# A two-layer attention and expert kernel: the list of steps arranged anew from end to end

## Chip, cores, metric

Eight cores of one Trainium2 chip run the same program, each on its own 128 tokens of the output. The metric is the device time of the slowest core, in microseconds. Each core has TensorE (PE in the profile), VectorE (DVE), ScalarE (ACT), GpSimd (POOL) and SyncE (SP, which here only issues DMAs).

## The reference, cut

Two batches of 512 tokens of width 128, 16 heads of width 8, a context of 77 tokens, 8 experts with 512 hidden units of which two count per token.

```python
# layer 0
q = _ln(latents, sa_ln_g, sa_ln_b)
x = latents + _mha(q, q, sa_in_w, sa_in_b, sa_out_w, sa_out_b)
qc = _ln(x, ca_q_ln_g, ca_q_ln_b)
kv = _ln(tokens, ca_kv_ln_g, ca_kv_ln_b)
x = x + _mha(qc, kv, ca_in_w, ca_in_b, ca_out_w, ca_out_b)
x = _fuse_moe(x, moe_ln_g, ...)      # x + sum of two gated experts: gelu(h @ w1 + b1) @ w2 + b2
# layer 1
x = _layernorm(x + _attn(x, x, x, ..., True), ln1_g, ln1_b)      # causal
x = _layernorm(x + _attn(x, encoder_output, encoder_output, ..., False), ln2_g, ln2_b)
x = _layernorm(x + _moe(x, router_w, router_b, e_w1, e_b1, e_w2, e_b2), ln3_g, ln3_b)
```

_mha and _attn are softmax(q k / sqrt(8)) v over 16 heads, with projections before and after.

## The kernel before

Each core holds one batch's 512 tokens (its own 128 first, four tiles of 128) and computes layer 0 for all of them, since layer 1's self-attention needs them as keys, and layer 1 for its own 128 alone. Nothing is exchanged between cores. Attentions are numbered 0 (self, layer 0), 1 (cross, layer 0), 2 (self, layer 1) and 3 (cross, layer 1). Layer 0 goes in two halves of 256 tokens (h), and heads in four groups of four, two groups at a time (gp), so that an item of attention is (a, h, gp).

The order is not that of the code: the string ORDER (lines 92 to 126) lists some 400 steps, each with a name and indices, *n meaning n times. plan() (line 129) turns it into PLAN, and every engine's program is a loop over PLAN in which it does its own part of each step that concerns it, with waits on semaphores. No engine passes one of its steps before the step ahead of it is issued. The steps that matter here:

- norma, normb, normc: a layer norm on VectorE: statistics (L858, L861), an inverse root in eleven small linked steps for a half of the tokens (L870 to L879), the scaling (L882). turn transposes on TensorE (L551) and ScalarE writes the result out (L496).
- kproj, qproj, ckproj: projections on TensorE. ScalarE writes a rounded high part (L477), VectorE the rest (L893); the three high-part buffers are reused. For attention 0, SP then moves K into its place with four DMAs (L346), when both token halves of a head-group pair are done; ScalarE has zeroed that place at the start (L463). For attention 2, VectorE writes a qproj in eight steps of 32 partitions. For ckproj POOL then makes four masked copies, kc_m (L441).
- max: scores on TensorE (L635, L644, L645, L649) into a bank, and a row maximum on VectorE (L936, L941). mcols (L953 to L958) makes columns of them, mt transposes these (L658) and VectorE adds them to q (L967).
- unit: scores again (L681, L697) into one of two wide PSUM buffers, and the exponential on ScalarE (L520) into a ring of six buffers P. av: the product with V (L727). oev (ScalarE, L538), otr (L735, then VectorE's division, L977 and L983), aturn (L551, L501) and oproj (L748, VectorE's addition, L990) follow. vproj and cvproj make V (L612, L620, L927).
- route, rsoft, rgate, gturn, gbias: the router on VectorE, with an exponential on ScalarE (L544) for rsoft and rgate.
- fc1: an expert's first product, in layer 0 from split weights with three passes (L797 to L799), in layer 1 with one (L801), and ScalarE's Gelu (L530). fc2: the second product (L812) and VectorE's weighted addition (L1064).
- wsplit e: SP loads an expert's weights (L355, L356), POOL splits the first matrix (L452 a cast, L454 a subtraction). wload: SP loads an expert of layer 1 when layer 0's last use of that place is written (L366). watt: SP loads an attention's weights. resid: POOL adds the output bias to x (L416 and on). maskr and qzero are POOL's too.

All results in RING_KINDS (line 88) but the first four in EARLY share three PSUM banks in turn, in the order of the list (L153): TensorE waits, in front of step n of that ring, until step n - 3 has been read out.

```python
            for s in PLAN:
                if s in RING or s in EARLY:
                    bank = bank_of(s)
                    bank_written = signals(s)[0]
                    if s in RING and RING[s] >= BANKS:
                        pe.wait_ge(done[RING[s] % BANKS], RING[s] // BANKS)
```

Of the kernel before, what the change touches and what calls it, by code (L numbers as in the profile page):

```python
# [80 lines left out]
def consumer(s):  # L81
# [16 lines left out]
    mt 0 0 1; unit 0 0 0; max 0 1 0 *2; av 0 0 0; max 0 1 0; unit 0 0 1; max 0 1 1; max 0 1 0; unit 0 0 1; max 0 1 0;
    max 0 1 1; unit 0 0 1; max 0 1 0; av 0 0 0; max 0 1 0; oev 0 0 0; max 0 1 0; unit 0 0 1; max 0 1 1; unit 0 0 1;
    mcols 0 1 0; max 0 1 1; av 0 0 1; max 0 1 1 *2; unit 0 0 1; mt 0 1 0; max 0 1 1; unit 0 0 1; max 0 1 1;  # L100
    unit 0 0 1; max 0 1 1; av 0 0 1; max 0 1 1; unit 0 1 0 *2; max 0 1 1 *3; av 0 0 1; max 0 1 1; unit 0 1 0;
    max 0 1 1 *2; unit 0 1 0; otr 0 0 0; mcols 0 1 1; av 0 0 1; oev 0 0 1; unit 0 1 0 *2; wsplit; otr 0 0 1;
# [1068 lines left out]
```

## Time and profile before

| | |
|---|---|
| median of 3 runs | 264.2 us (264.12 to 265.61) |
| profiled execution, its own time | 265.4 us |
| span of its slowest core (3), first to last instruction | 263.3 us |
| spans of the eight cores | 257.9 to 263.3 us |
| busy in the span | PE 221.4 us, DVE 160.6, ACT 137.1, POOL 37.7 |

Busy time of PE is from modelled ends of pipelined matmuls, and overlapping ones count once. The granted clock is a share of 2.4 GHz. In a timeline row stand the start in us from the span's start, the busy time of the merged instructions, engine, line, operation, tiles written and read, the count, and in brackets how long the engine was idle before it and what released it.

### The profile page before, as it was taken

The page shows a single profiled execution, that of the slowest core. Times are in us where ns is not written, and L with a number is a line of the kernel's source. Part 1 is how long each engine was busy: PE and PEld are TensorE (multiplying, and loading weights), DVE is VectorE, ACT ScalarE, POOL GpSimd, SP SyncE. Part 2 cuts the span into 40 slices and gives each one's busy share as a digit, 9 for nine tenths or more (in the row PEclk, how much of TensorE's full clock was granted, in tenths as well). Part 3 has the DMA queues.
Part 4 walks back from the last instruction along what each step waited for, and adds up shares of the span by engine and source line. Part 5 has one row for each costly group of instructions (what it writes and reads, how often), then busy time and mean ns, then how long its engine had stood idle before and what let it go on. Part 6 is the DMA issues. An engine that isn't in the chain of part 4 may idle for free. (4 is left out here: it accounts for less than half of the span.)

```text
span 263.3 us, 4677 instructions; the slowest of 8 cores (257.9 to 263.3 us)
## 1 busy us (share of the span) xinstructions
PE 221.4 (84%) x1691; PEld 178.0 (68%) x1691; DVE 160.6 (61%) x520; ACT 137.1 (52%) x249; POOL 37.7 (14%) x63
## 2 busy tenths in 40 slices
...
GB/s 146 273 61 125 197 157 174 146 2 1 2 0 2 2 33 69 0 2 1 102 0 4 80 159 74 230 20 80 1 2 0 2 0 0 0 0 5 0 0 10
DMA packets 7390, 14.26 MB, mean 54 GB/s; under 512 B 883, under 2 KB 1736, under 8 KB 7368
## 3 DMA queue, kind: packets, MB, share of 16 engines
...
q14 instruction: 9, 0.07, 0.1%
HBM read 12.86 MB, written 0.07 MB: 49 GB/s over the span
## 5 line engine op out<-in xcount | busy, mean ns | idle before, releaser
L520 ACT ACTIVATE P<-ps_sc 128x1024 f32<-128x1024 f32 (+2 forms) x46 | 43.6, 986 | 36.8 <-PE ps_sc L697 36.5
L936 DVE TENSOR_REDUCE m_raw<-ps_ring 128x1 f32<-128x512 f32 (+1 forms) x96 | 52.3, 594 | 6.3 <-PE ps_ring L635 3.4
L530 ACT ACTIVATE P<-ps_sc,cols 128x256 f32<-128x256 f32 (+1 forms) x96 | 33.6, 448 | 24.0 <-PE ps_sc L799 20.6
L812 PE MATMUL ps_ring<-w,P 128*128 128x128 f32 x320 | 38.2, 275 | 0.0
L812 PEld LDWEIGHTS ps_ring<-w,P 128*128 128x128 f32 x320 | 36.9, 192 | 0.2
L635 PE MATMUL ps_ring<-k_m,q 128*128 128x512 f32 x64 | 28.6, 541 | 3.2 <-DMA k_m<-k_st 2.7
L1064 DVE SCALAR_TENSOR_TENSOR x<-ps_ring,comb,x 128x128 f32<-128x128 f32 x39 | 12.2, 347 | 28.9 <-PE ps_ring L812 27.3
L477 ACT ACTIVATE hi_part<-ps_ring,cols 128x256 fp32r<-128x256 f32 (+2 forms) x40 | 17.9, 523 | 19.5 <-PE ps_ring L595 9.8
L635 PEld LDWEIGHTS ps_ring<-k_m,q 128*128 128x128 f32 x64 | 13.4, 226 | 13.2 <-DVE m_raw L936 6.8
L727 PE MATMUL ps_o<-P,v_aug 128*32 128x256 f32 (+1 forms) x384 | 21.5, 349 | 0.2 <-ACT P L520 0.2
L697 PEld LDWEIGHTS ps_sc<-q,k_m 128*128 128x128 f32 x128 | 18.8, 196 | 3.8 <-ACT P L520 1.3
L697 PE MATMUL ps_sc<-q,k_m 128*128 128x256 f32 x128 | 21.4, 297 | 0.0
L797 PE MATMUL ps_sc<-mT_hi,w_hi 128*128 128x256 f32 x64 | 19.9, 310 | 0.0
L798 PE MATMUL ps_sc<-mT_lo,w_hi 128*128 128x256 f32 x64 | 18.7, 292 | 0.0
L799 PE MATMUL ps_sc<-mT_hi,w_lo 128*128 128x256 f32 x64 | 18.6, 291 | 0.0
L441 POOL TENSOR_SCALAR kc_m<-kc,cols 128x312 fp32r<-128x312 f32 x8 | 8.4, 1066 | 56.6 <-DVE kc L893 56.6
L727 PEld LDWEIGHTS ps_o<-P,v_aug 128*32 128x32 f32 x384 | 9.9, 109 | 7.5 <-issue 2.5
L644 PE MATMUL ps_ring<-mask_r,ident_r 128*128 128x256 f32 x32 | 11.2, 367 | 3.1 <-DVE k_m L893 2.4
L893 DVE SCALAR_TENSOR_TENSOR q<-ps_ring,cols,hi_part 128x256 fp32r<-128x256 f32 (+1 forms) x18 | 7.3, 449 | 10.4 <-ACT hi_part L477 10.0
L798 PEld LDWEIGHTS ps_sc<-mT_lo,w_hi 128*128 128x128 f32 x64 | 12.8, 200 | 0.1
L797 PEld LDWEIGHTS ps_sc<-mT_hi,w_hi 128*128 128x128 f32 x64 | 12.7, 199 | 0.1
L799 PEld LDWEIGHTS ps_sc<-mT_hi,w_lo 128*128 128x128 f32 x64 | 12.8, 199 | 0.0
...
## 6 DMA issues: line engine op xcount, KB each, us to landing
...
```

Of the source, the lines that this page charges most:

```text
L477: ins = act.activation(hi_part[i % HI_PARTS][:, c:c + w], bank[:, c:c + w], ACT.Identity, bias=col(bias + low[0]), scale=col(low[1]))
L520: act.activation(P[t % PRING][0:p, :, 0:w], ps_sc[t % 2][0:p, :, 0:w], ACT.Exp, scale=float(HD) ** -0.5, **hidden_keys).then_inc(wide_done, 1)
L530: ins = act.activation(dst, src, ACT.Gelu, bias=col(COL_B1 + (L * E + e) * NC + c))
L635: pe.matmul(bank[:, :], q[a][:, 2 * gp + g, q0 + t * 128:q0 + (t + 1) * 128], k_m[:, 2 * gp + g, j, :], start=True, stop=True).then_inc(ba ...
L697: ins = pe.matmul(sc[0:p, jj, i * nq:(i + 1) * nq], keys, q[a][:, g, qs], start=True, stop=True)
L727: ins = pe.matmul(ps_o[R * j:R * (j + 1), 0:nq], vals, pr, start=g == 0 and kb == 0, stop=g == 1 and kb == last)
L797: pe.matmul(dst, w_hi[e][:, m], mT_hi[:, n], start=True, stop=False)
L798: pe.matmul(dst, w_hi[e][:, m], mT_lo[:, n], start=False, stop=False)
L799: ins = pe.matmul(dst, w_lo[e][:, m], mT_hi[:, n], start=False, stop=True)
L812: ins = pe.matmul(bank[:, i * 128:(i + 1) * 128], hidden(P[t % PRING], L, c)[:, i * 128:(i + 1) * 128], w, start=c == 0, stop=c == NC - 1)
L936: dve.tensor_reduce(m_raw[i % 2][:, t, g, j:j + 1], bank[:, 0:S if a == 0 else S // HALVES], AX.X, ALU.max).then_inc(bank_done, 1)
L1064: ins = dve.scalar_tensor_tensor(x[:, t, :], bank[:, i * 128:(i + 1) * 128], comb[:, t, e:e + 1], onto[:, t, :], ALU.mult, ALU.add)
```

## The change

The string ORDER is replaced by another that lists the same 406 steps in another order, and ITEMS, formerly written out, is read from the list (it comes out the same). Nothing else differs. Core of the diff; lines that begin with a minus are the old list's, those with a plus the new one's.

Start, down to the first units:

```diff
-    resid 0 0; resid 0 1; norma sa; normb sa; norma ctx; normc sa; turn sa; normb ctx; normc ctx; kproj 0 1 0;
-    turn ctx; kproj 0 0 0; qproj 0 1 0; kproj 0 1 1; maskr; qproj 0 0 0; ckproj 0; vproj 0; kproj 0 0 1; qproj 0 0 1;
-    qproj 0 1 1; max 0 0 1 *6; max 0 0 0 *16; max 0 0 1; mcols 0 0 0; max 0 0 1; mt 0 0 0; max 0 1 0 *2; unit 0 0 0;
+    norma sa; normb sa; normc sa; turn sa; maskr; norma ctx; normb ctx; kproj 0 0 0; kproj 0 0 1; qproj 0 1 1;
+    normc ctx; qproj 0 0 0; qproj 0 1 0; wsplit; kproj 0 1 0; qproj 0 0 1; kproj 0 1 1; max 0 0 0 *3; resid 0 0;
+    turn ctx1; max 0 0 0 *3; wsplit; max 0 0 0 *3; vproj 0; max 0 0 0 *2; turn ctx; max 0 0 0 *5; max 0 0 1;
+    mcols 0 0 0; max 0 0 1 *2; mt 0 0 0; wsplit; max 0 0 1; max 0 1 0; max 0 0 1; unit 0 0 0 *2; max 0 0 1 *3;
...
+    mt 0 0 1; av 0 0 0; max 0 1 0 *2; ckproj 0; unit 0 0 1 *2; av 0 0 0; max 0 1 0; max 0 1 1; unit 0 0 1;
```

End of the first attention and the second:

```diff
-    unit 0 1 1; qzero; max 1 0 0 *2; mcols 1 0 0; av 0 1 1; max 1 0 1 *2; av 0 1 1; oev 0 1 1; max 1 0 1 *2;
-    otr 0 1 1; mt 1 0 0; resid 1 0; mcols 1 0 1; aturn 0 1; cvproj 0; mt 1 0 1; oproj 0 1; watt 2; unit 1 0 0 *2;
-    unit 1 0 1; av 1 0 0; oev 1 0 0; unit 1 0 1; norma caq 1; normb caq 1; normc caq 1; turn caq 1; otr 1 0 0;
-    qproj 1 1 0; qproj 1 1 1; av 1 0 1; oev 1 0 1; otr 1 0 1; max 1 1 1; max 1 1 0 *4; max 1 1 1; aturn 1 0;
-    mcols 1 1 0; max 1 1 1 *2; mt 1 1 0; oproj 1 0; resid 1 1; mcols 1 1 1; norma moe 0; unit 1 1 0; mt 1 1 1;
-    unit 1 1 0; unit 1 1 1 *2; av 1 1 0; oev 1 1 0; normb moe 0; normc moe 0; turn moe 0; turn ctx1; otr 1 1 0;
-    av 1 1 1; oev 1 1 1; otr 1 1 1; route 0 0; fc1 0 0; rgate 0 0; aturn 1 1; fc1 0 0 *2; oproj 1 1; norma moe 1;
+    av 0 1 1; max 1 0 1; otr 0 1 0; max 1 0 1; unit 0 1 1 *2; max 1 0 0 *2; av 0 1 1; mcols 1 0 0; max 1 0 1 *2;
+    av 0 1 1; mt 1 0 0; oev 0 1 1; otr 0 1 1; mcols 1 0 1; aturn 0 1; mt 1 0 1; oproj 0 1; qzero; norma caq 1;
+    unit 1 0 0; normb caq 1; normc caq 1; unit 1 0 0; unit 1 0 1 *2; av 1 0 0; oev 1 0 0; turn caq 1; otr 1 0 0;
+    qproj 1 1 0; qproj 1 1 1; av 1 0 1; max 1 1 0; oev 1 0 1; max 1 1 0; resid 1 0; otr 1 0 1; max 1 1 1;
+    max 1 1 0 *2; max 1 1 1; resid 1 1; aturn 1 0; mcols 1 1 0; max 1 1 1 *2; mt 1 1 0; mcols 1 1 1; oproj 1 0;
+    wsplit; norma moe 0; unit 1 1 0; mt 1 1 1; unit 1 1 0; normb moe 0; normc moe 0; unit 1 1 1 *2; av 1 1 0;
+    oev 1 1 0; turn moe 0; av 1 1 1; oev 1 1 1; otr 1 1 0; otr 1 1 1; fc1 0 0 *2; aturn 1 1; route 0 0; rgate 0 0;
```

In the new list that wsplit is number 6 of 0 to 7; number 7 stands behind normc moe 1. In the old one all eight stand ahead of qzero. Layer 0's second half of experts, and layer 1's self-attention:

```diff
-    resid 2 0; turn x1 0; fc2 0 1; qproj 2 0 1; kproj 2 1 0; fc1 0 1; kproj 2 0 0; fc1 0 1; max 2 0 1; gturn 0 1;
-    fc1 0 1; max 2 0 1; qproj 2 0 0; fc1 0 1; fc2 0 1 *3; max 2 0 0; fc2 0 1; max 2 0 0 *2; fc1 0 1; max 2 0 0;
-    fc2 0 1 *2; gbias 0 1; wload; max 2 0 1; wload *3; max 2 0 1; turn x1 1; max 2 0 0 *2; kproj 2 0 1;
-    max 2 0 0 *10; max 2 0 1; mcols 2 0 0; max 2 0 1; mt 2 0 0; kproj 2 1 1; max 2 0 1 *2; unit 2 0 0 *2;
-    max 2 0 1 *6; wload *3; max 2 0 1 *2; mcols 2 0 1; cvproj 1; unit 2 0 0 *2; mt 2 0 1; vproj 2; ckproj 1;
+    fc2 0 0; wload; fc2 0 0 *2; fc1 0 1; turn x1 0; fc1 0 1; fc2 0 1; gturn 0 1; kproj 2 0 0; kproj 2 1 0; wload;
+    fc1 0 1; qproj 2 0 0; qproj 2 0 1; fc1 0 1 *2; fc2 0 1; max 2 0 0; fc2 0 1; max 2 0 1; resid 2 0; fc1 0 1;
+    max 2 0 0 *2; fc2 0 1; max 2 0 1; fc2 0 1; max 2 0 1 *2; fc1 0 1; max 2 0 0; gbias 0 1; fc2 0 1; max 2 0 0;
+    fc2 0 1; wload; max 2 0 1; fc2 0 1; max 2 0 0 *2; turn x1 1; max 2 0 0; max 2 0 1 *2; kproj 2 0 1; max 2 0 1;
+    kproj 2 1 1; max 2 0 0 *2; max 2 0 1; max 2 0 0; wload; max 2 0 1; max 2 0 0 *5; max 2 0 1; mcols 2 0 0;
+    max 2 0 1 *2; mt 2 0 0; vproj 2; max 2 0 1; unit 2 0 0; max 2 0 1 *2; unit 2 0 0; mcols 2 0 1; unit 2 0 0;
+    mt 2 0 1; av 2 0 0; unit 2 0 0; unit 2 0 1 *2; av 2 0 0; oev 2 0 0; unit 2 0 1 *2; watt 3; otr 2 0 0; ckproj 1;
+    av 2 0 1 *2; oev 2 0 1; otr 2 0 1; aturn 2 0; oproj 2 0; norma ln1; normb ln1; wload; normc ln1; cvproj 1;
```

Layer 1's cross-attention and experts:

```diff
-    otr 2 0 1; aturn 2 0; oproj 2 0; norma ln1; normb ln1; normc ln1; resid 3 0; turn ln1; qproj 3 0 0; max 3 0 0 *2;
-    mcols 3 0 0; mt 3 0 0; qproj 3 0 1; unit 3 0 0 *2; max 3 0 1 *2; mcols 3 0 1; av 3 0 0; oev 3 0 0; mt 3 0 1;
-    unit 3 0 1 *2; av 3 0 1; oev 3 0 1; otr 3 0 0; otr 3 0 1; aturn 3 0; oproj 3 0; norma ln2; normb ln2; normc ln2;
-    resid 4 0; turn ln2; route 1 0; rsoft 1 0; fc1 1 0 *2; rgate 1 0; fc1 1 0 *2; fc2 1 0 *2; fc1 1 0 *2; fc2 1 0;
-    fc1 1 0; gturn 1 0; fc2 1 0 *2; gbias 1 0; fc1 1 0; fc2 1 0 *3; norma ln3; normb ln3; final
+    turn ln1; qproj 3 0 0; wload; qproj 3 0 1; max 3 0 0 *2; mcols 3 0 0; max 3 0 1 *2; mt 3 0 0; unit 3 0 0;
+    mcols 3 0 1; mt 3 0 1; unit 3 0 0; unit 3 0 1; wload; unit 3 0 1; av 3 0 0; oev 3 0 0; av 3 0 1; otr 3 0 0;
+    oev 3 0 1; resid 3 0; otr 3 0 1; aturn 3 0; oproj 3 0; norma ln2; normb ln2; normc ln2; turn ln2; route 1 0;
+    rsoft 1 0; fc1 1 0; resid 4 0; fc1 1 0 *3; rgate 1 0; fc2 1 0 *2; fc1 1 0; fc2 1 0; fc1 1 0; fc2 1 0; gturn 1 0;
+    fc2 1 0; wload; fc1 1 0 *2; fc2 1 0 *2; gbias 1 0; fc2 1 0; norma ln3; normb ln3; final
```

## Rows read from the trace of the kernel before

**Rows 1.** Windows, five stretches of core 3 (busy us and count by engine, then clock, DMA)
```profile
42.30:92.60 50.30, 50.30 (x464) 35.21 (x463) 38.51 (x87) 35.16 (x41) 9.94 (x10) 0.98 0.10 33
92.60:119.70 27.10, 22.21 (x163) 14.60 (x164) 19.35 (x79) 14.66 (x24) 1.45 (x2) 0.94 0.09 25
119.70:182.30 62.60, 62.06 (x509) 60.68 (x508) 30.27 (x120) 35.90 (x85) 1.19 (x2) 0.97 0.24 79
182.30:212.00 29.70, 24.54 (x233) 19.29 (x233) 18.62 (x62) 14.10 (x21) 4.20 (x4) 0.94 0.01 1
212.00:238.40 26.40, 12.22 (x72) 8.39 (x72) 10.91 (x44) 5.43 (x13) 1.81 (x4) 0.50 0.00 1
```

**Rows 2.** Timeline, start to first unit (start us, length us, engine, line, tiles)
```profile
19.98 6.21 SPq L346 DMA_DIRECT2D k_m<-k_st  x8
...
25.43 3.68 DVE L936 TENSOR_REDUCE m_raw<-ps_ring 128x1 f32<-128x512 f32 x6
...
39.97 0.50 DVE L957 TENSOR_SCALAR m_cols<-m_raw 128x16 fp32r<-128x16 f32 x1
...
42.34 1.22 PE L697 MATMUL ps_sc<-q,k_m 128*128 128x256 f32 x4
```

**Rows 3.** Timeline of TensorE, a maximum ahead of an av, and ckproj
```profile
18.23 1.01 PE L603 MATMUL ps_ring<-ctxT,watt 128*128 128x78 f32 x8
...
61.17 0.40 PE L635 MATMUL ps_ring<-k_m,q 128*128 128x512 f32 x1
...
61.49 1.07 PE L727 MATMUL ps_o<-P,v_aug 128*32 128x256 f32 x16
```

**Rows 4.** Timeline, mcols 1 0 0 and 1 0 1 on VectorE beside POOL
```profile
90.85 0.78 DVE L957 TENSOR_SCALAR m_cols<-m_raw 128x16 fp32r<-128x16 f32 x1
...
91.56 0.74 POOL L416 TENSOR_TENSOR res<-x,rows 128x256 f32<-128x256 f32 x1
...
91.67 0.67 DVE L958 SCALAR_TENSOR_TENSOR m_cols<-m_raw,m_cols 128x16 fp32r<-128x16 f32 x1
...
92.26 1.62 DVE L941 TENSOR_REDUCE m_raw<-ps_ring 128x4 f32<-128x308 f32 x4
...
94.95 0.17 DVE L957 TENSOR_SCALAR m_cols<-m_raw 128x16 fp32r<-128x16 f32 x1
```

**Rows 5.** Timeline of POOL, the last wsplit and kc_m of layer 1
```profile
51.06 1.28 POOL L454 TENSOR_TENSOR w_lo<-w_raw,w_hi 128x512 fp32r<-128x512 f32 x1
...
204.58 4.20 POOL L441 TENSOR_SCALAR kc_m<-kc,cols 128x312 fp32r<-128x312 f32 x4 [50.29 <-DVE kc L893]
```

**Rows 6.** Timeline, two fc2 with an fc1 between, a qproj split, a wait
```profile
151.16 1.95 PE L812 MATMUL ps_ring<-w,P 128*128 128x128 f32 x16
...
154.38 1.95 PE L812 MATMUL ps_ring<-w,P 128*128 128x128 f32 x16
...
168.14 2.88 DVE L893 SCALAR_TENSOR_TENSOR k_m<-ps_ring,cols,hi_part 32x128 fp32r<-32x128 f32 x8 [1.69 <-ACT hi_part L477]
...
186.91 0.36 PE L644 MATMUL ps_ring<-mask_r,ident_r 128*128 128x256 f32 x1 [2.08 <-DVE k_m L893]
```

**Rows 7.** Windows of core 3, clock while maxima run
```profile
30.00:40.00 10.00, 9.70 (x17) 4.32 (x15) 10.00 (x18) 0.00 (x0) 5.79 (x7) 0.50 0.55 181
...
188.00:189.00 1.00, 1.00 (x5) 1.00 (x6) 0.91 (x3) 0.00 (x0) 0.00 (x0) 0.54 0.00 0
```

**Rows 8.** Timeline of VectorE, maxima between two units of item 2 0 0
```profile
196.18 2.80 DVE L936 TENSOR_REDUCE m_raw<-ps_ring 128x1 f32<-128x256 f32 x8 [0.35 <-PE ps_ring L645]
```

**Rows 9.** Timeline of layer 1's cross-attention, both qproj and the last oev
```profile
216.35 1.19 PE L595 MATMUL ps_ring<-qcT,watt 128*128 128x128 f32 x4 [0.64 <-ACT qcT L496]
...
221.60 1.18 PE L595 MATMUL ps_ring<-qcT,watt 128*128 128x128 f32 x4
...
230.75 0.28 ACT L538 ACTIVATE o_sb<-ps_o 128x128 f32<-128x128 f32 x1 [1.28 <-PE ps_o L727]
```

**Rows 10.** Timeline of TensorE, its wait in the last experts
```profile
247.85 2.16 PE L801 MATMUL ps_sc<-mT,w 128*128 128x128 f32 x16 [1.05 <-ACT P L530]
```

More of the change, by code:

```diff
@@ L59, in q_tiles @@
     return HT if a < 2 else 1
-ITEMS = [(0, 0, 0), (0, 0, 1), (0, 1, 0), (0, 1, 1), (1, 0, 0), (1, 0, 1), (1, 1, 0), (1, 1, 1),
-         (2, 0, 0), (2, 0, 1), (3, 0, 0), (3, 0, 1)]
-ITEM = {it: i for i, it in enumerate(ITEMS)}
 def n_max(a):
@@ L98 @@
[L98 to L102, printed above, removed]
@@ L103 @@
-    av 0 1 0; aturn 0 0; mt 0 1 1; unit 0 1 0 *2; wsplit; oproj 0 0; norma caq 0; normb caq 0; wsplit *2; av 0 1 0;
-    unit 0 1 1 *2; av 0 1 0; unit 0 1 1; av 0 1 0; oev 0 1 0; wsplit *2; unit 0 1 1; normc caq 0; turn caq 0;
-    unit 0 1 1; otr 0 1 0; av 0 1 1; qproj 1 0 0; qproj 1 0 1; unit 0 1 1 *2; av 0 1 1; max 1 0 0 *2; wsplit *2;
-    unit 0 1 1; qzero; max 1 0 0 *2; mcols 1 0 0; av 0 1 1; max 1 0 1 *2; av 0 1 1; oev 0 1 1; max 1 0 1 *2;
-    otr 0 1 1; mt 1 0 0; resid 1 0; mcols 1 0 1; aturn 0 1; cvproj 0; mt 1 0 1; oproj 0 1; watt 2; unit 1 0 0 *2;
```

18 lines of the change are left out of this document (13 added, 5 removed).

## Prediction, made blind

> **What bounds the kernel now.** I read the stretches first, then the order of instructions inside each, then the chain that ended last. The reader should see in the table of stretches [rows 1] that there is no single bound. In the first self-attention (42.3 to 92.6) TensorE is busy for 50.30 of 50.30 us, in the experts of layer 0 (119.7 to 182.3) for 62.06 of 62.60, at clocks of 0.98 and 0.97. In the second attention (92.6 to 119.7) it has gaps, in layer 1's self-attention (182.3 to 212) too, and in layer 1's cross-attention (212 to 238.4) it works 12.22 of 26.40 us at half clock: there a chain from engine to engine sets the time. So a new order pays in three ways: work is put into gaps, a chain loses a step that stood in its way, or, in the two full stretches, TensorE gets less to do or fewer waits. Every engine goes through its own extract of one list in order, and all small PSUM results share a ring of three banks: a step in the wrong place blocks what follows it on its engine, and, through the ring, on TensorE.
>
> **The change, stretch by stretch.** The two lists hold the same 406 steps, so no instruction is added or saved, and ScalarE changes between its exponential and its Gelu as often as before (nine times). All terms are against the profiled execution (265.4 us, 2.1 us of it outside the span of 263.3); the median of the runs shown is 264.2, so I apply the difference to that.
>
> *Start and first attention.* Today the K projections of head groups 2 and 3 come first, their transfers start at 19.98, the first row maximum stands at 25.43, and the maxima are taken 23 deep (7 of item 0 0 1, 16 of 0 0 0) before the first mcols at 39.97, 0.63 us each; the first score unit starts at 42.34 [rows 2]. The new list puts both K projections of groups 0 and 1 first, which I count as 2 us for the first maximum (two projections fewer in front of the transfers), and needs only 17 maxima before mcols: 23.5 + 17 x 0.63, some 0.9 for vproj, which now stands among them, gives 35.1. From there to the first unit I leave 2.7 instead of 2.4, for three maxima more: 37.8, so 4.5 us sooner. But behind it TensorE is full, and what was not done before the first unit must be done now: 22 maxima stand before it instead of 26, four more at 0.32; ckproj 0 has moved in, 1.01; two maxima of item 1 0 1 and cvproj 0 come before the last av, an estimated 0.7 [rows 3]. 4.5 - 1.3 - 1.0 - 0.7 leaves 1.5; VectorE, which the maxima fill just as far, could eat all of it, and the end of TensorE's early idling at half clock could give 3.5. I take **-2.0** (bounds -3.5 to 0), above the 1.5 because the half clock also ends sooner.
>
> *Second attention.* Two of the four maxima of item 1 0 1 and cvproj no longer stand between the last av and oproj 0 1, 0.41 each on VectorE (1.62 for four, [rows 4]), and turn caq 1 meets a freer ScalarE: -1.3 (bounds -2.0 to 0). Against it stands POOL. Today POOL is through with every wsplit at 52.3 [rows 5]; now wsplit 6 follows resid 1 1, so its cast and its subtraction, the latter 1.28 us long, run beside normb caq 1, eleven small VectorE steps on which everything waits. What that costs is shown by mcols 1 0 0: its first step took 0.78 us instead of the 0.17 of the next mcols, and its second took 0.67 and ended at 92.3, when POOL's addition ended [rows 4]. VectorE stood still until POOL's instruction was over. So I charge the length of the two POOL instructions less what overlaps anyway, +1.5 (bounds 0 to 1.9). Stretch: **+0.2**.
>
> The Trainium skill, "SBUF — State Buffer", section "Who interferes with whom", makes this a rule: VectorE and GpSimd share one port pair as an exclusive lock, and a VectorE instruction with two SBUF inputs, or one in a two-port mode, blocks fully against GpSimd reads. The trace agrees in the two steps that it shows (0.78 and 0.67 us). By the rule every step of normb is exposed and bn_stats is not, which speaks against the new places of wsplit 6 and ckproj 1: 1.5 and 1.0 us; without it neither would cost anything and the sum would be lower by 2.5.
>
> *Experts of layer 0.* TensorE is full, so only what it does and waits for counts. turn ctx1 has left the stretch before it (-0.2), four more maxima of layer 1 stand in front of turn x1 1 (12 for 8, +0.9 in an estimate of 0.23 each, done in shadow today), and the two waits it now has, about 0.3, may go. New is a wait. The list has kproj 2 0 0, kproj 2 1 0, fc1, qproj 2 0 0, qproj 2 0 1, two fc1, fc2, one max, fc2. On VectorE one qproj of this attention costs eight steps of 32 partitions, 2.88 us [rows 6]; today the two lie some eight us apart. In the new list they follow two K splits (1.8) and each other, so the second is written out about 11.2 us after kproj 2 0 0 starts on TensorE: 5.4 until ScalarE has made its first high part, behind the two K parts and a Gelu, and 2 x 2.88. The fc2 that comes four ring steps later needs that very bank. TensorE gets there after its projections and one fc1 (3.8) and then two fc1, one fc2 and the max: an fc1 with an fc2 takes 3.22 (151.16 to 154.38, [rows 6]), so 4.8 and 0.3: at 8.8. It waits **2.4 to 2.6 us**, with nothing behind it that may pass. After the nearest wait in the trace, 2.08 us in front of 186.91 [rows 6], the granted clock was 0.54 in the us from 188 [rows 7], practically the 1.2 GHz level. Here TensorE is full, so half of any such time is lost. I count on 3.2 us at that level, as an estimate between none and the ten of [rows 7]: 0 to 1.6 for a short fall; the row is near, I take 1.6. Stretch: -0.2 + 0.9 - 0.3 + 2.5 + 1.6 = **+4.5** (bounds 0 to 6).
>
> *Layer 1's self-attention.* Today eight maxima (2.80 us on VectorE, [rows 8]) stand between the second and the third unit, and kproj 2 1 1 waits behind mt 2 0 0. The new list projects both halves of K at once and mixes the rest among the units, while four fewer maxima are left. The first exponential comes 1 us later, but then ScalarE runs its eight almost without a gap: I count otr 2 0 1 1.6 us sooner. **-1.6** (bounds -3 to 0). ckproj 1 goes behind unit 2 0 1, so its kc_m on POOL, 4.20 us from 204.58 today, beside an idle VectorE [rows 5], now runs into norm ln1: by the price above up to 2 us, less because bn_stats and the first steps pass, **+1.0** (0 to 2).
>
> *Layer 1's cross-attention.* Pure chain. Today qproj 3 0 1 stands behind mt 3 0 0 and starts at 221.60, 5.25 us after qproj 3 0 0 at 216.35; the last oev is at 230.75, 14.4 after it [rows 9]. In the new list it follows at once, and the two halves go through maxima, mcols, mt and units side by side. VectorE's steps then interleave and av 3 0 0 waits for all four units; I count the last oev 12.0 us after qproj 3 0 0. **-2.4** (bounds -3.5 to -1). cvproj 1 falls into the wait for the turn and is free; if POOL's kc_m came 4.9 us later still, the first maximum would wait for it.
>
> *Last experts.* Today rgate stands behind two fc1: two table changes of ScalarE fall between the Gelus that TensorE needs, and it waits 1.05 us at 247.85 [rows 10] and has smaller gaps. Behind four fc1, the changes lie beside fc1 and two fc2 that are ready. From there TensorE runs through: **-1.7** (bounds -2 to -0.5).
>
> Sum: -2.0 + 0.2 + 4.5 - 1.6 + 1.0 - 2.4 - 1.7 = **-2.0 us**. 263.3 becomes a span of 261.3, the median 264.2 becomes 262.2.
>
> SP's queue: watt 3 falls behind four wload, each of which waits for an fc1 of the second half; it is issued near 165, ckproj 1 wants it near 205. wsplit 0 goes between the two sets of K transfers; the second set is wanted only 10 us later. The last wload is written last in the list, but SP waits for nothing but its semaphores. All free; without that cover a 5 us transfer would be seen.
>
> **Rivals.** *The clock holds, or the wait is not there* (a shorter ScalarE queue would let the first split start sooner). For it: shorter waits in the second attention, with clock 0.94 on the mean [rows 1], cost little. Against: 2.88 us twice is firm. Clock alone: 264.2 - 3.6 = 260.6; without the wait too 258.1. Chance 0.25, faster.
>
> *POOL costs nothing*: the small steps find gaps, or operands of two or four elements pass. For it: only two steps are seen held, none of a norm. Against: both of these are. 262.2 - 2.5 = 259.7. Chance 0.12.
>
> *The clock does not come back.* From 30 to 40 us TensorE is granted 0.50 throughout, although it counts as busy for 9.70 of 10 us [rows 7]. Place: the expert stretch behind the wait, with some 17 us of full-rate work left. Each us at half clock costs half, and the forecast holds 3.2 of them. At ten, as in that row, 265.6, slower than now; at all 17 us of work, 269.1. It decides from 4 us more (the gain is gone), and from 9.2 more the kernel is over 1% slower. Against: the maxima of that row leave TensorE partly unused, fc1 and fc2 don't. Chance 0.13.
>
> *The first attention gives nothing*, since two engines are full there: 264.2, chance 0.10.
>
> **How the numbers follow.** The forecast has 0.40, with an own range of 260.8 to 263.8. Within 1% (261.6 to 266.8, about what a measurement of this kernel can tell) lie 0.36 of it, 0.02 of the second rival, 0.03 of the third and 0.07 of the last: 0.48. Faster: 0.04 + 0.25 + 0.10 = 0.39. Slower: 0.10 + 0.03 = 0.13. The range goes down to the first rival without its wait and up to the third at ten us: 258.0 to 265.3.
>
> **What would show it.** The first unit near 38 us; TensorE idle for 2.5 us before the third fc2 of the second half in layer 0, released by VectorE's split, and a low clock behind it; normb caq 1 stretched beside w_lo, normb ln1 beside kc_m; the last oev of the cross-attention about 12 us after its first qproj; no wait of 1 us in the last experts. I am wrong if the first unit comes sooner and the end of the first attention doesn't, if TensorE runs through the projections of layer 1, or if normb keeps its length beside POOL.

## The result, and the profile after

The changed kernel takes 262.75 us (median of 20 runs) where the kernel before takes 264.38 (20 runs): ratio 0.9937, 95% interval 0.9918 to 0.9956, so 1.7 us faster. The forecast was 262.2 us, and a change of less than 1%. The profiled execution has a span of 261.4 us on its slowest core (263.3 before) and of 260.7 on core 3, whose rows are shown, as before.

The sum came out near, but its terms did not all. The table sets each against the same marks in both profiles (end of the last av of the first attention, start of the first fc1, start of turn x1 1, end of the last av of item 2 0 1, starts of qproj 3 0 0 and of the first fc1 of layer 1, end of the span); the last column is the mean of all eight cores.

| stretch | forecast | core 3 | eight cores |
|---|---|---|---|
| start and first attention | -2.0 | +0.04 | +0.47 |
| second attention | +0.2 | +0.06 | +0.32 |
| experts of layer 0 | +4.5 | +3.25 | +3.91 |
| self-attention of layer 1 | -1.6 | -2.66 | -2.35 |
| norm ln1 beside kc_m | +1.0 | +0.46 | +0.43 |
| cross-attention of layer 1 | -2.4 | -2.78 | -2.78 |
| last experts | -1.7 | -0.99 | -1.06 |
| sum | -2.0 | -2.62 | -1.06 |

Windows of core 3 after, by the same stretches as [rows 1] (busy us and count of PE, PEld, DVE, ACT, POOL, then granted clock, DMA share, GB/s); they are cut at the steps of the table, and the fifth takes norm ln1 and the cross-attention together:

```profile
38.95:92.60 53.65, 53.45 (x479) 37.11 (x477) 42.07 (x101) 35.95 (x45) 10.26 (x10) 0.98 0.07 22
92.60:119.82 27.22, 22.01 (x155) 14.78 (x155) 19.78 (x73) 14.30 (x23) 3.53 (x5) 0.87 0.08 25
119.82:185.63 65.81, 63.13 (x519) 61.96 (x519) 31.57 (x124) 36.02 (x85) 2.79 (x4) 0.97 0.25 75
185.63:210.01 24.38, 21.63 (x219) 16.27 (x219) 14.75 (x47) 13.43 (x19) 0.00 (x0) 1.00 0.01 1
210.01:237.17 27.16, 14.11 (x80) 9.62 (x80) 12.50 (x55) 6.29 (x16) 6.00 (x8) 0.59 0.00 0
```

The first attention grew from 50.30 to 53.65 us, and TensorE counts as busy throughout in both. Its start, in the timeline (answers to [rows 2]):

```profile
17.47 2.60 SPq L349 DMA_DIRECT2D k_m<-k_st  x4
...
23.18 1.88 DVE L939 TENSOR_REDUCE m_raw<-ps_ring 128x1 f32<-128x512 f32 x3
...
30.00 0.88 DVE L930 TENSOR_TENSOR v_aug<-ps_ring,rows 128x128 f32<-128x128 f32 x4 [0.97 <-PE ps_ring L615]
...
35.67 0.62 DVE L960 TENSOR_SCALAR m_cols<-m_raw 128x16 fp32r<-128x16 f32 x1
...
38.95 1.91 PE L700 MATMUL ps_sc<-q,k_m 128*128 128x256 f32 x8
```

The first maximum comes 2.25 us sooner, the first unit 3.4 instead of the 4.5 forecast: VectorE waits 0.97 us for vproj, and from mcols to the unit it takes 3.28 us, not 2.7.

Norm caq 1 on VectorE beside POOL's wsplit 6:

```profile
97.91 0.61 POOL L455 CAST w_hi<-w_raw 128x512 fp32r<-128x512 f32 x1
97.99 0.55 DVE L873 TENSOR_SCALAR rstd<-mv 128x2 f32<-128x2 f32 x1
98.57 0.17 DVE L874 TENSOR_SCALAR rstd<-rstd 128x2 int32<-128x2 int32 x1
98.59 1.28 POOL L457 TENSOR_TENSOR w_lo<-w_raw,w_hi 128x512 fp32r<-128x512 f32 x1
98.78 1.11 DVE L880 TENSOR_TENSOR rstd<-rstd 128x2 f32<-128x2 f32 x1
99.92 0.16 DVE L881 TENSOR_TENSOR rstd<-rstd 128x2 f32<-128x2 f32 x1
```

Two steps end where POOL's instruction ends, 0.55 and 1.11 us instead of 0.17 and 0.16: 1.3 us. And the new wait in the experts of layer 0 (both qproj splits on VectorE, the fc2 on TensorE), with the clock behind it:

```profile
160.65 5.80 DVE L896 SCALAR_TENSOR_TENSOR k_m<-ps_ring,cols,hi_part 32x128 fp32r<-32x128 f32 x16 [1.74 <-issue]
...
166.50 3.08 PE L815 MATMUL ps_ring<-w,P 128*128 128x128 f32 x16 [2.40 <-DVE k_m L896]
```

```profile
166.00:168.00 2.00, 1.50 (x10) 1.50 (x11) 1.37 (x5) 0.00 (x0) 0.00 (x0) 0.83 0.89 285
168.00:170.00 2.00, 2.00 (x11) 2.00 (x11) 0.38 (x2) 0.00 (x0) 0.00 (x0) 0.50 0.28 108
170.00:172.00 2.00, 2.00 (x17) 2.00 (x16) 0.56 (x2) 0.16 (x1) 0.00 (x0) 0.82 0.00 0
```

The wait is the forecast one in place, releaser and length: 2.40 us, and the clock goes to 0.50 for some 3 us of a stretch that stood at 1.00.

### The profile page after: what moved, and what is told of

It is laid out like the page before. It is cut to its first block and busy times, and to the rows that moved or that the text cites. A ratio compares the mean times of both kernels' runs of the same rounds, so it can differ in the third digit from the quotient of the medians.

```text
span 261.4 us, 4678 instructions; the slowest of 8 cores (258.4 to 261.4 us)
## 1 busy us (share of the span) xinstructions
PE 220.9 (85%) x1691; PEld 176.9 (68%) x1691; DVE 161.0 (62%) x520; ACT 136.7 (52%) x249; POOL 37.7 (14%) x63
## 5 line engine op out<-in xcount | busy, mean ns | idle before, releaser
L815 PE MATMUL ps_ring<-w,P 128*128 128x128 f32 x320 | 41.0, 283 | 2.4 <-DVE k_m L896 2.4
L815 PEld LDWEIGHTS ps_ring<-w,P 128*128 128x128 f32 x320 | 38.9, 199 | 2.9 <-DVE k_m L896 2.6
L638 PEld LDWEIGHTS ps_ring<-k_m,q 128*128 128x128 f32 x64 | 12.6, 210 | 13.6 <-DVE m_raw L939 7.1
L800 PE MATMUL ps_sc<-mT_hi,w_hi 128*128 128x256 f32 x64 | 18.9, 295 | 0.1
L801 PE MATMUL ps_sc<-mT_lo,w_hi 128*128 128x256 f32 x64 | 18.1, 282 | 0.0
L800 PEld LDWEIGHTS ps_sc<-mT_hi,w_hi 128*128 128x128 f32 x64 | 12.1, 189 | 0.3 <-issue 0.3
L896 DVE SCALAR_TENSOR_TENSOR k_m<-ps_ring,cols,hi_part 32x128 fp32r<-32x128 f32 (+1 forms) x24 | 9.1, 391 | 5.3 <-ACT hi_part L480 3.3
L801 PEld LDWEIGHTS ps_sc<-mT_lo,w_hi 128*128 128x128 f32 x64 | 12.1, 189 | 0.0
L802 PEld LDWEIGHTS ps_sc<-mT_hi,w_lo 128*128 128x128 f32 x64 | 12.1, 189 | 0.0
```

What stands on the lines that cost most here:

```text
L638: pe.matmul(bank[:, :], q[a][:, 2 * gp + g, q0 + t * 128:q0 + (t + 1) * 128], k_m[:, 2 * gp + g, j, :], start=True, stop=True).then_inc(ba ...
L800: pe.matmul(dst, w_hi[e][:, m], mT_hi[:, n], start=True, stop=False)
L801: pe.matmul(dst, w_hi[e][:, m], mT_lo[:, n], start=False, stop=False)
L802: ins = pe.matmul(dst, w_lo[e][:, m], mT_hi[:, n], start=False, stop=True)
L815: ins = pe.matmul(bank[:, i * 128:(i + 1) * 128], hidden(P[t % PRING], L, c)[:, i * 128:(i + 1) * 128], w, start=c == 0, stop=c == NC - 1)
L896: return dve.scalar_tensor_tensor(dst, bank[r, c:c + w], cols[r, bias:bias + 1], hi_part[i % HI_PARTS][r, c:c + w].bitcast(f32), ALU.add, ...
```

## The experiments

Twelve kernels, each with a profile and five rounds beside the kernel before. Ratios are to the kernel before, whose changed version stands at 0.9937. Stretches are means over eight cores; those that an edit doesn't touch repeat within some 0.4 us in the two attentions, counted from the first unit, and 0.1 us from turn x1 1 to the first fc1 of layer 1. The time up to the first unit repeats less well: in the five kernels whose lists agree through the last av of the first attention (the changed one, qproj201_later, ckproj1_early, cross_serial, last_experts_old) the first unit comes at 37.7 to 38.4 us, the last av ends at 91.2 to 92.1 and the first fc1 starts at 118.6 to 119.5. A difference of less than 0.9 us in one of these times is therefore not shown by two profiles. All edits are to the list of steps alone.

### wsplit6_early

```diff
-    mcols 0 1 1; norma caq 0; av 0 1 0; wsplit; mt 0 1 1;
+    mcols 0 1 1; norma caq 0; av 0 1 0; wsplit *2; mt 0 1 1;
...
-    mcols 1 1 1; oproj 1 0; wsplit; norma moe 0;
+    mcols 1 1 1; oproj 1 0; norma moe 0;
```

> The new list with wsplit 6 put directly behind wsplit 5, so that POOL is through with it some 30 us before normb caq 1. Theory (POOL's cast and subtraction hold VectorE, and the held norm is on the path): the step of 0.55 us and the step of about 1.1 us in normb caq 1 go back to 0.16 each, the norm from 97.99 to 102.09 (core 3) takes 1.3 us less, the first fc1 comes 1.0 to 1.3 us sooner, and the time is 1.0 to 1.3 us under the changed kernel's. Rival (ScalarE or TensorE is late there anyway, and the held norm is cover): norm shorter by 1.3 us, first fc1 and the time the same within 0.3 us.

Ratio 0.9863 (0.9823 to 0.9904). The held steps are back at 0.17 and 0.16 us, the second attention takes 25.57 us instead of 27.12. POOL's hold is real and was on the path; the rival falls. Beyond that the experts of layer 0 took 64.42 instead of 65.59, although the wait is unchanged; core 3:

```profile
163.32 2.05 PE L815 MATMUL ps_ring<-w,P 128*128 128x128 f32 x16 [2.40 <-DVE k_m L896]
```

```profile
163.00:165.00 2.00, 1.68 (x15) 1.68 (x16) 1.21 (x4) 0.00 (x0) 0.00 (x0) 1.00 0.89 226
165.00:167.00 2.00, 2.00 (x20) 2.00 (x19) 0.94 (x3) 0.00 (x0) 0.00 (x0) 1.00 0.47 178
```

Behind the same 2.40 us the clock stayed at 1.00 on seven of eight cores in this execution. Part of this run's gain, some 1.2 us, is therefore not the edit's.

### qproj201_later

```diff
-    fc1 0 1; qproj 2 0 0; qproj 2 0 1; fc1 0 1 *2; fc2 0 1; max 2 0 0; fc2 0 1; max 2 0 1; resid 2 0; fc1 0 1;
-    max 2 0 0 *2; fc2 0 1; max 2 0 1; fc2 0 1; max 2 0 1 *2; fc1 0 1; max 2 0 0; gbias 0 1;
+    fc1 0 1; qproj 2 0 0; fc1 0 1 *2; fc2 0 1; max 2 0 0; fc2 0 1; qproj 2 0 1; resid 2 0; fc1 0 1; max 2 0 0;
+    fc2 0 1; fc1 0 1; max 2 0 0; fc2 0 1; max 2 0 1 *3; max 2 0 0; gbias 0 1;
```

> The new list with qproj 2 0 1 put behind two fc2 later (and the last fc1 and the maxima of that item shifted accordingly), so that its bank is wanted only after two fc1, one fc2 and a maximum. Theory (wait of 2.4 us plus a fall of the clock that follows from it, some 1.6 us): no wait of over 1 us on TensorE between turn x1 0 and turn x1 1, granted clock 1.0 there, the stretch from the first fc1 to turn x1 1 shorter by 3.5 to 4.2 us, total 3 to 4 us less. Rival 1 (the clock falls anyway, whatever waits): only 2.4 us less, clock near 0.5 for some 3.5 us in that stretch. Rival 2 (VectorE's splits are only shifted and the wait comes back at another step): a new wait of 1.5 us or more, total within 1 us.

Ratio 0.9823 (0.9782 to 0.9865). The stretch takes 62.66 us on every core, 2.93 less on the mean. No wait over 0.5 us and no fall of the clock is left (core 3; answers to the third row of the first fence):

```profile
119.80:182.50 62.70, 62.07 (x520) 60.47 (x519) 31.69 (x124) 35.70 (x85) 2.44 (x3) 1.00 0.30 79
```

Against 65.8 with the fall and 64.2 without it, the wait is worth 1.5 us net and the fall another 1.6. Rivals 1 and 2 fall. The gain is a little short of the 3.5 expected: of the 2.4 us of the wait 0.9 come back elsewhere in the stretch, and where is open.

### both_mended

Both edits above together.

> The new list with wsplit 6 behind wsplit 5 and qproj 2 0 1 behind two fc2 later, both edits as tried alone. Theory (separate stretches, so the gains add): second attention 25.6 us, experts of layer 0 62.7 us, total 4.3 to 4.9 us under the changed kernel, some 2.3% under the kernel before. Rival (the clock's fall in the experts is what both edits took away, so they share part of the gain): total 3 to 3.5 us under the changed kernel.

Ratio 0.9807 (0.9784 to 0.9829), median 259.05 us. Second attention 25.72, experts 62.66: the gains add stretch by stretch (span 3.8 us shorter on the mean). The total is 3.4 us below the changed kernel by the ratios and 3.7 by the medians, less than the 4.3 expected and nearer to the rival's number: alone, wsplit6_early had the clock's fall left out on seven cores.

### ckproj1_early

```diff
-    mt 2 0 1; av 2 0 0; unit 2 0 0; unit 2 0 1 *2; av 2 0 0; oev 2 0 0; unit 2 0 1 *2; watt 3; otr 2 0 0; ckproj 1;
+    mt 2 0 1; watt 3; ckproj 1; av 2 0 0; unit 2 0 0; unit 2 0 1 *2; av 2 0 0; oev 2 0 0; unit 2 0 1 *2; otr 2 0 0;
```

> The new list with ckproj 1 (and watt 3 ahead of it) moved from behind otr 2 0 0 to behind mt 2 0 1, so that POOL's kc_m is over before normb ln1. Theory on record (kc_m holds normb ln1 as wsplit 6 holds normb caq 1): 1.0 us less from the last av of layer 1's self-attention to qproj 3 0 0. Theory from the trace of the changed kernel (only one step is held, 0.44 for 0.16 us): 0.3 us less there. Rival (what ckproj 1 takes from TensorE, ScalarE and VectorE among the units costs more than that): self-attention longer by 0.5 to 1.5 us, total slower by up to 1 us.

Ratio 0.9967 (0.9943 to 0.9991), 0.8 us above the changed kernel's, with intervals that touch. From the last av to qproj 3 0 0 0.46 us less (7.56 to 7.10), in the self-attention 0.79 more (24.31 to 25.10): the rival. By these stretches the new place of ckproj 1 is the better one by 0.3 us. What kc_m costs norm ln1 is seen in the changed kernel's timeline:

```profile
211.22 4.19 POOL L444 TENSOR_SCALAR kc_m<-kc,cols 128x312 fp32r<-128x312 f32 x4 [59.81 <-DVE kc L896]
...
214.13 0.27 DVE L878 TENSOR_SCALAR rstd<-rstd 128x1 f32<-128x1 f32 x1
214.44 0.44 DVE L882 SCALAR_TENSOR_TENSOR rstd<-rstd 128x1 f32<-128x1 f32 x1
214.91 0.27 DVE L878 TENSOR_SCALAR rstd<-rstd 128x1 f32<-128x1 f32 x1
215.22 0.16 DVE L882 SCALAR_TENSOR_TENSOR rstd<-rstd 128x1 f32<-128x1 f32 x1
```

POOL is at work until 215.41, but only one step of the norm is longer than usual, by 0.28 us.

### old_head

```diff
-    norma sa; normb sa; normc sa; turn sa; maskr; norma ctx; normb ctx; kproj 0 0 0; kproj 0 0 1; qproj 0 1 1;
...
-    mcols 0 0 0; max 0 0 1 *2; mt 0 0 0; wsplit; max 0 0 1; max 0 1 0; max 0 0 1; unit 0 0 0 *2; max 0 0 1 *3;
+    resid 0 0; resid 0 1; norma sa; normb sa; norma ctx; normc sa; turn sa; normb ctx; normc ctx; kproj 0 1 0;
...
+    qproj 0 1 1; max 0 0 1 *6; max 0 0 0 *16; max 0 0 1; mcols 0 0 0; max 0 0 1; mt 0 0 0; max 0 1 0 *2; unit 0 0 0;
+    wsplit; turn ctx1; wsplit *2; unit 0 0 0 *2; max 0 0 1; wsplit; unit 0 0 0; max 0 0 1 *2; unit 0 0 0;
```

> The new list with the old list's order from its beginning through the first unit, the remaining steps in the new order. Prediction on record: the early first unit is worth 1.5 to 2 us at the end of the first attention, so this is 1.5 to 2 us slower than the changed kernel. Theory from the trace (from the first unit on TensorE is full; the time that the new head saves is paid back with the steps that it puts off): first unit some 3 us later, last av of the first attention within 0.7 us of the changed kernel's, total within 0.7 us.

Ratio 0.9981 (0.9948 to 1.0014). First unit at 40.93 instead of 38.32, then 52.10 us to the last av instead of 53.76: the last av comes 0.95 us later. The new head by itself is worth about 1 us, between the two theories, but hardly more than such a time repeats. This kernel has the old head, and from its first unit to the last av it takes 52.10 us where the kernel before takes 50.24: what follows the head has become 1.86 us dearer. About 0.3 of that is the clock: summed over windows of 1 us, the granted clock is short of 1.00 by 1.6 us in this stretch and by 1.3 in the kernel before's.

### vproj_ckproj_early

```diff
-    kproj 0 1 1; max 0 0 0 *3;
+    kproj 0 1 1; turn ctx; ckproj 0; vproj 0; max 0 0 0 *3;
```

> The new list with turn ctx, ckproj 0 and vproj 0 put ahead of the first maximum, where TensorE waits 1.7 us for K's transfer. Theory (from the first unit on TensorE is full, so what it does in its early wait is saved later): the first maximum up to 1 us later, the first unit 0 to 1.5 us later, from the first unit to the last av 1.0 to 1.5 us less, last av of the first attention 0 to 1 us sooner. Rival (VectorE and the maxima bound the first 40 us and whatever is put ahead of them is lost at the end): last av 0.5 to 1.5 us later.

Ratio 0.9967 (0.9947 to 0.9987). First maximum on VectorE 3.4 us later, since TensorE waits 1.78 us for ctxT and VectorE writes two results more; first unit 1.5 later, 0.77 us saved behind it, last av 0.74 later. The theory falls with the first maximum, and the rival fits: TensorE's early wait is no free place, because the steps put there stand in front of the maxima on VectorE.

### old_first_attention

On the list of both_mended: the old order from the beginning through the last av of the first attention, then the remaining steps in the new order (the four that the new list has ahead of that av stand right behind it; only the end of the stretch is shown).

```diff
-    av 0 1 1; max 1 0 1; otr 0 1 0; max 1 0 1; unit 0 1 1 *2; max 1 0 0 *2; av 0 1 1; mcols 1 0 0; max 1 0 1 *2;
-    av 0 1 1; mt 1 0 0; oev 0 1 1; otr 0 1 1;
+    qproj 1 0 0; qproj 1 0 1; unit 0 1 1 *2; av 0 1 1; max 1 0 0 *2; wsplit *2; unit 0 1 1; qzero; max 1 0 0 *2;
+    mcols 1 0 0; av 0 1 1; max 1 0 1 *2; av 0 1 1; turn ctx1; cvproj 0; max 1 0 1 *2; mt 1 0 0; oev 0 1 1; otr 0 1 1;
```

> The list with both mends, but in the old list's order from its beginning through the last av of the first attention (all wsplits there too). Prediction on record: the new order of this stretch is worth 2.0 us at its end and 1.3 us in the second attention, so the first fc1 comes 3.3 us later than with both mends alone, total 3.3 us slower. Theory from the trace: the last av comes 0.5 to 0.7 us sooner, and what the new order had put in (cvproj 0, turn ctx1, two maxima of item 1 0 1) costs 1.2 us behind it: first fc1 0.3 to 0.9 us later, total 0.3 to 0.9 us slower.

Ratio 0.9799 (0.9760 to 0.9839). The last av comes at 90.86 instead of 92.24, the second attention takes 27.55 instead of 25.72, the first fc1 comes 0.45 us later. So the new order loses 1.4 us up to the last av and gets 1.8 back in the second attention. What the forecast priced at 3.3 us is worth 0.45, less than such a time repeats, and the total can't be told from both_mended's. The stretch from the first unit to the last av, which repeats better, is 54.1 us in the new order and 50.2 in the old. TensorE's weight loads in it (core 3), by what released them, first of both_mended, then of old_first_attention:

```profile
PEld ps_ring L638 <- DVE m_raw L939: 2.3, 8, 0.4
...
PEld ps_sc L700 <- ACT P L523: 0.5, 3, 0.2
PEld ps_ring L738 <- DVE m_raw L939: 0.4, 1, 0.4
...
PEld ps_ring L661 <- DVE m_raw L939: 0.3, 1, 0.3
PEld ps_o L730 <- ACT P L523: 0.2, 1, 0.2
```

```profile
PEld ps_sc L698 <- ACT P L521: 1.3, 4, 0.4
PEld ps_o L728 <- ACT P L521: 1.0, 4, 0.4
...
PEld ps_ring L636 <- DVE m_raw L937: 0.3, 2, 0.2
PEld ps_o L728 <- DVE m_raw L937: 0.2, 1, 0.2
```

And the same stretches in windows, in that order:

```profile
37.45:91.23 53.78, 53.50 (x479) 36.75 (x477) 42.52 (x101) 35.88 (x45) 12.67 (x13) 0.99 0.09 31
```

```profile
41.34:91.49 50.15, 50.15 (x464) 35.14 (x463) 38.10 (x87) 35.20 (x41) 9.44 (x10) 0.98 0.08 28
```

In the new order TensorE's weight loads for the next maximum, transposition or mt wait for VectorE to have read a ring bank (m_raw), 3.0 us in all; in the old one 0.5. PE's own column hides it: 53.50 of 53.78 and 50.15 of 50.15. PEld's doesn't: the stretch is 3.63 us longer, the weight loads only 1.61. But the waits for VectorE are not the whole of it. The weight loads wait for ScalarE's exponential (P) 0.7 us in the new order and 2.3 in the old, so both kinds together make 3.7 and 2.8 us and account for less than 1 us of the 3.63.

### four_steps_back

On both_mended: the four steps that the new list draws into the first attention go back behind its last av.

```diff
-    turn ctx1; max 0 0 0 *3;
+    max 0 0 0 *3;
...
-    unit 0 1 0; cvproj 0; av 0 1 0;
+    unit 0 1 0; av 0 1 0;
...
-    mcols 1 0 0; max 1 0 1 *2; av 0 1 1; mt 1 0 0; oev 0 1 1; otr 0 1 1; mcols 1 0 1; aturn 0 1; mt 1 0 1;
+    mcols 1 0 0; av 0 1 1; mt 1 0 0; oev 0 1 1; max 1 0 1 *2; otr 0 1 1; mcols 1 0 1; aturn 0 1; cvproj 0; mt 1 0 1;
...
-    turn moe 0; av 1 1 1;
+    turn moe 0; turn ctx1; av 1 1 1;
```

> The list with both mends, in which the four steps that the new order draws into the first attention (turn ctx1, cvproj 0 and the last two maxima of item 1 0 1) stand where the old list has them. Compared with both mends alone. Theory (they are what eats the early start: about 0.4 + 0.4 + 2 x 0.3 on a full TensorE): last av of the first attention 1.2 to 1.5 us sooner, second attention 1.2 to 1.8 us longer, first fc1 within 0.5 us, total within 0.5 us. On record, 0.7 us for them. Rival (the order of the other steps among the units is what costs): last av less than 0.6 us sooner, and the second attention the longer all the same, total 0.6 to 1.2 us slower.

Ratio 0.9795 (0.9763 to 0.9827). Last av 0.42 us sooner, first fc1 0.40 later, second attention 0.82 longer. The rival had the total 0.6 to 1.2 us slower, and it is not. My theory falls (1.2 to 1.5 us for the last av), and the rival holds in its main point: most of what the first attention has become longer by is not these four steps. The differences at the last av and the first fc1 are no larger than what such times repeat by; the second attention's is. The waits for m_raw stay (2.8 us on the mean of eight cores, both_mended 2.9, old_first_attention 0.6).

### qzero_later

On both_mended:

```diff
-    oproj 0 1; qzero; norma caq 1;
+    oproj 0 1; norma caq 1;
...
-    normc moe 1; wsplit; fc1 0 0;
+    normc moe 1; wsplit; qzero; fc1 0 0;
```

> The list with both mends (wsplit 6 early, qproj 2 0 1 later) and qzero moved from behind oproj 0 1 to behind wsplit 7. Theory (POOL's memset and the resid behind it hold VectorE in mcols 1 0 0, 0.83 and 0.67 us where 0.17 and 0.19 are usual): both steps at 0.2 us, 1.1 us less on VectorE; of it 0.2 to 0.5 us at the first fc1, since the transposition that VectorE waits for next ends only some 0.4 us ahead. Rival (the steps wait for something else): they keep 0.83 and 0.67 us, first fc1 the same.

Ratio 0.9775 (0.9733 to 0.9816), median 258.87 us. POOL's memset (qzero) and the first step of mcols 1 0 0 in both_mended, then that step in this kernel:

```profile
88.57 1.81 POOL L437 MEMSET k_m<- 128x2048 f32 x1 [24.60 <-PE ps_sc L700]
...
89.59 0.83 DVE L960 TENSOR_SCALAR m_cols<-m_raw 128x16 fp32r<-128x16 f32 x1
```

```profile
90.42 0.18 DVE L960 TENSOR_SCALAR m_cols<-m_raw 128x16 fp32r<-128x16 f32 x1
```

All eight cores show it, and the second step goes from 0.67 to 0.19 us. The second attention is 0.21 us shorter, where 0.2 to 0.5 were expected, but it repeats within 0.4 us only; the total can't be told from both_mended's. By their medians these two are the fastest of all kernels here; the intervals of old_first_attention and four_steps_back overlap theirs.

### old_first_qzero_later

The list of old_first_attention with qzero directly behind wsplit 7. That list has wsplit 7 two steps ahead of qzero, with one unit between, so the edit moves qzero ahead by one step and not later.

> The list with both mends, the old first attention and qzero behind wsplit 7. If the two edits are independent: the last one's time less what the run with qzero alone saves, 0.2 to 0.5 us.

Ratio 0.9815 (0.9774 to 0.9857): last av 0.12 and first fc1 0.14 us sooner than in old_first_attention. The edit doesn't try what was meant. POOL's own order is the same, its memset runs at the same place (core 3: 88.71 and 88.23 us), and both steps of mcols 1 0 0 stay held (0.77 and 0.67 us). Whether a later qzero saves time behind the old first attention is open.

### cross_serial

The new list, with layer 1's cross-attention in the old order but for qproj 3 0 1:

```diff
-    qproj 3 0 0; wload; qproj 3 0 1; max 3 0 0 *2; mcols 3 0 0; max 3 0 1 *2; mt 3 0 0; unit 3 0 0;
-    mcols 3 0 1; mt 3 0 1; unit 3 0 0; unit 3 0 1; wload; unit 3 0 1; av 3 0 0; oev 3 0 0; av 3 0 1;
+    wload *2; qproj 3 0 0; qproj 3 0 1; max 3 0 0 *2; mcols 3 0 0; mt 3 0 0; unit 3 0 0 *2; max 3 0 1 *2;
+    mcols 3 0 1; av 3 0 0; oev 3 0 0; mt 3 0 1; unit 3 0 1 *2; av 3 0 1;
```

> The new list with layer 1's cross-attention in the old order but for one step: qproj 3 0 1 stays right behind qproj 3 0 0 (maxima, mcols, mt, units of the second half stand behind the first half's as in the old list). Theory on record (the place of qproj 3 0 1 is what counts): from qproj 3 0 0 to the last av within 0.7 us of the 11.6 us of the changed kernel. Rival (the halves have to run side by side; moving the projection alone shifts the wait to mcols, mt and units): 13 to 14.4 us there, total 1.5 to 2.8 us slower.

Ratio 1.0019 (0.9989 to 1.0050). From qproj 3 0 0 to the last av 13.31 us: 14.35 in the old order, 11.57 in the new. Moving the projection is worth 1.04 us, running the halves side by side 1.74: the rival.

### last_experts_old

```diff
-    rsoft 1 0; fc1 1 0; resid 4 0; fc1 1 0 *3; rgate 1 0; fc2 1 0 *2; fc1 1 0; fc2 1 0; fc1 1 0; fc2 1 0; gturn 1 0;
-    fc2 1 0; wload; fc1 1 0 *2; fc2 1 0 *2; gbias 1 0; fc2 1 0;
+    rsoft 1 0; wload; resid 4 0; fc1 1 0 *2; rgate 1 0; fc1 1 0 *2; fc2 1 0 *2; fc1 1 0 *2; fc2 1 0; fc1 1 0; gturn 1 0;
+    fc2 1 0 *2; gbias 1 0; fc1 1 0; fc2 1 0 *3;
```

> The new list with the old list's order behind rsoft 1 0 (rgate behind two fc1, the later fc1 and fc2 as before). Theory (the gates among the Gelus are what TensorE waits for): the wait of about 1.05 us on TensorE is back, the stretch from the first fc1 of layer 1 to the end is 24.4 us instead of 23.4, total 1.0 us slower. On record: 1.7 us. Rival (the difference of the two profiles there is the clock's level at the first fc1, not the order): stretch within 0.3 us of 23.4.

Ratio 1.0007 (0.9989 to 1.0025). The stretch is 24.53 us instead of 23.36, and TensorE's waits name the Gelu again (in the changed kernel this row is gone):

```profile
PE ps_sc L803 <- ACT P L532: 1.1, 1, 1.1
```

So the order makes 1.2 us, not 1.7.

## Why the prediction came out as it did

**Start and first attention (-2.0, measured +0.47): the step that failed.** The sign that the prediction itself names for being wrong is there: the first unit comes sooner and the end of the first attention doesn't. In its terms:

- The head was to bring the first unit 4.5 us sooner and brought it 3.05 (eight cores): the time from the first maximum to the first unit fell by 0.8 us, not by 2.6. On core 3 vproj takes 1.85 us of VectorE's time (0.97 waiting, 0.88 writing) where 0.9 stood, and mcols to the unit 3.28 where 2.7 stood.
- Behind the first unit 3.0 us were charged, and the stretch grew by 3.5 (50.24 to 53.76). Of the put-off steps, four maxima and ckproj 0, priced at 2.3, old_head shows 1.66, so the head as such gains 0.95. The remaining order, priced at 0.7 for steps drawn in, costs 1.86 between the old and the new order behind the same head, and four_steps_back shows that most of this is not those steps.
- The 0.5 us added because the half clock ends sooner are not there. It ends sooner by as much as the first unit comes sooner: behind the first unit the clock is short of 1.00 by 1.31 us in the kernel before and 1.33 in the changed one (eight cores, summed over windows of 1 us).

What makes the rest dear is known in part. The text read [rows 1] as "TensorE is busy for 50.30 of 50.30 us" and so counted only work, at the old price. From the start of one product to the start of the next, the 38 maxima of the stretch take 0.29 us each in the kernel before, and the 42 now take 0.32: 2.4 us more in all, of which 1.1 are the dearer ones. ckproj 0 takes 0.8 us, cvproj 0 and the two maxima of item 1 0 1 take 0.7, as priced, and the other steps 0.4 less. The dearer maxima fit the weight loads' waits for VectorE (m_raw), 0.6, 1.2 and 2.9 us on the mean of eight cores in old_first_attention, old_head and both_mended, with stretches of 50.21, 52.10 and 54.11. That these waits are the cause is argued, not shown: from the kernel before to the changed one they rise from 0.6 to 1.9 us, while those for ScalarE's P fall from 2.3 to 0.4 (eight cores), so both together get shorter. Which swap of steps makes the maxima dearer was not tried.

The Trainium skill, "Perfetto Trace Analysis", section "Identifying the Most-Contended Engine", says that TensorE's matmul busy share is no good measure of how close a kernel is to its roofline, and that the weight loads' busy share and the share of peak FLOPs are to be used instead. The trace agrees in that PE hides the difference: in the two windows of old_first_attention's section PE stands at 99 and 100%, PEld at 68 and 70%.

**Second attention (+0.2, measured +0.32): right, in both terms.** POOL's hold was priced at 1.5; undoing it gives 1.55. What is left, 25.57 against 26.81, is -1.24 where -1.3 stood; this stretch repeats within 0.4 us, so the near agreement of both sizes is in part luck.

**Experts of layer 0 (+4.5, measured +3.91).** The wait (2.4 to 2.6) is 2.40 us on every core, and the fall (1.6) is worth 1.6, 65.8 against 64.2, where it happens. It didn't happen on core 2 of the profiled execution. The wait itself was mis-sized, not in length but in cost: 2.5 us were charged, and 64.2 against 62.66 without it is 1.5. The rest was priced at +0.4 and is +1.0: without the wait the stretch takes 62.66 us, before it took 61.4 on six cores and 62.6 on the two whose clock fell to 0.97, 61.69 on the mean. The slower-side rival, a clock that doesn't come back, is not seen in any profile; the first rival is seen on one core here and on seven in wsplit6_early.

**Self-attention (-1.6, measured -2.35)** was too cautious, in two parts that the cores of the kernel before tell apart. On four of them the granted clock was 0.94 and the stretch took 27.0 us, on the other four it was 1.00 and the stretch took 26.3. Here are core 3 and core 4:

```profile
182.28:209.24 26.96, 23.23 (x229) 18.66 (x229) 17.66 (x56) 13.54 (x19) 4.20 (x4) 0.94 0.01 2
```

```profile
180.36:206.62 26.26, 22.47 (x229) 17.75 (x229) 17.14 (x56) 13.53 (x19) 4.19 (x4) 1.00 0.00 2
```

In the changed kernel all eight cores have 1.00 there and take 24.3 us. So the order is worth 2.0 us where 1.6 stood, and the fall of the clock that is gone [rows 7] another 0.4 on the mean of eight cores. The sum charged a fall in the experts and gave none back here.

**Norm ln1 beside kc_m (+1.0, measured +0.43): mis-sized.** The price of wsplit was carried over to an instruction of another kind. Only one small step was held, by 0.28 us; about 0.2 more is VectorE writing ckproj's rest in front of otr 2 0 1.

The Trainium skill, "SBUF — State Buffer", section "Who interferes with whom", has VectorE and GpSimd share one pair of SBUF ports, held by the one that starts first for its whole instruction; it has a VectorE step with two SBUF inputs contend with a GpSimd instruction that reads, and one in a two-port mode, which tensor_scalar can have, contend with GpSimd too. The cast, the subtraction and the memset agree (0.55, 1.11 and 0.83 us, each ending with POOL's instruction). The kc_m row doesn't: of two like steps with two inputs in its last quarter one took 0.44 us and the next 0.16, both before its end. The measurement decides: this pair costs 0.3 us.

**Cross-attention (-2.4, measured -2.78):** a little too cautious; forecast 12.0 us to the last oev, measured 11.6 on core 3 (217.50 to 229.13). The mechanism named first, the projection's place, is the smaller part (1.04 of 2.78, cross_serial).

**Last experts (-1.7, measured -1.06):** the right wait, 1.05 us, and the smaller gaps gave next to nothing.

So 1.06 us of mean span and 1.7 us of median stand against 2.0. That the sum came near is luck: a miss of 2.5 us at the start and one of 0.6 in the last experts were met by 2.3 us from four terms that were too dear or too cautious.

The working has slips that don't move the forecast. 3.8 + 4.8 + 0.3 is 8.9, not 8.8. The range ends at 265.3, where the rival it goes up to stands at 265.6. And 17 us of full-rate work would last 34 us at half clock, by the text's own rule 277.6 and not 269.1.
